# VectorE's walk loops take two chunks a turn instead of four, and GpSimd waits for the store of a slot's rows

**Trace summary.** How to read it: one execution, slowest core, us unless ns; L and a number is a source line. 1 busy time by engine, 2 the same in 40 slices (tenths; PEclk the granted TensorE clock), 3 DMA queues, 4 the chain that set the end, 5 groups by cost and what they waited for, 6 DMA issues and landing times. The chain is left out here.

```text
span 10626.2 us, 119263 instructions
## 1 busy us (share of the span) xinstructions
PE 4018.2 (38%) x20120; PEld 3419.9 (32%) x20121; DVE 3843.2 (36%) x9319; ACT 1435.4 (14%) x3265; POOL 5885.5 (55%) x5941
## 2 busy tenths in 40 slices
PE   1334433333331037753434443333333333333332
PEld 1333322333330026630233333333333333233332
DVE  5335564444441025578511211112132222422224
ACT  1000001111110025567300000000000000000000
POOL 0656775555556740038566666666645665355563
PEclk6555556666665556655666565555555555555555
DMA  1111112333331013310211111111111111111111
GB/s 45 43 40 42 44 34 66 93 93 92 92 92 23 8 43 102 102 50 1 72 52 55 54 53 44 42 43 43 43 46 40 43 42 41 40 41 41 41 42 40
DMA packets 364743, 548.66 MB, mean 52 GB/s; under 512 B 124118, under 2 KB 217130, under 8 KB 364666
## 3 DMA queue, kind: packets, MB, share of 16 engines
q0 software_dynamic: 186368, 330.08, 12.5%
q1 hardware_dynamic: 148346, 190.56, 6.0%
q10 hardware_dynamic: 29952, 27.28, 1.1%
HBM read 448.36 MB, written 99.13 MB: 52 GB/s over the span
## 5 line engine op out<-in xcount | busy, mean ns | idle before, releaser
L713 PE MATMUL PS<-GATHERED,OH 128*128 128x128 f32 (+1 forms) x10240 | 2412.0, 416 | 4071.1 <-issue 1645.8
L713 PEld LDWEIGHTS PS<-GATHERED,OH 128*128 128x128 f32 x10240 | 2139.2, 311 | 4390.3 <-issue 1934.2
L587 POOL DMA_INDIRECT GATHERED<-row_tab,IDX x2496 | 2458.5, 985 | 1848.8 <-issue 1018.0
L587 POOL DMA_INDIRECT GATHERED<-gat_tab,IDX x832 | 785.1, 944 | 754.1 <-DVEq L1685 474.6
L607 POOL DMA_INDIRECT list_dram<-REC_NOW,PLACE_NOW x832 | 958.9, 1152 | 318.6 <-issue 260.9
L587 POOL DMA_INDIRECT GATHERED<-typed_tab,IDX x832 | 839.5, 1009 | 505.9 <-issue 242.6
L587 POOL DMA_INDIRECT GATHERED<-typed_b_tab,IDX x832 | 808.8, 972 | 466.1 <-issue 250.4
L779 PE MATMUL PS<-IDENT,GATHERED 128*128 128x128 f32 x3328 | 586.0, 354 | 942.0 <-DVEq L1685 765.2
L1341 DVE TENSOR_SCALAR OH<-IOTA,DSTF,WF 128x128 f32 x2048 | 604.4, 359 | 920.8 <-issue 901.9
L779 PEld LDWEIGHTS PS<-IDENT,GATHERED 128*128 128x128 f32 x3328 | 541.9, 187 | 986.1 <-issue 984.1
L1357 DVE TENSOR_TENSOR X<-X,PS 128x128 f32 x512 | 146.5, 286 | 1688.1 <-remote 1096.6
(11 more groups left out here) (264 smaller groups left out, 4226.7 us busy)
## 6 DMA issues: line engine op xcount, KB each, us to landing
gat_rows<-GATHERED SPq DMA_DIRECT2D x208, 264.0 KB
GATHERED<-gat_rows SPq DMA_DIRECT2D x208, 264.0 KB
GATHERED<-row_tab,IDX POOLq DMA_INDIRECT x2496
ROWI<-dst_rows ACTq DMA_DIRECT2D x208, 128.0 KB
ROWI<-dst_rows SPq DMA_DIRECT2D x208, 128.0 KB
list_dram<-REC_NOW,PLACE_NOW POOLq DMA_INDIRECT x832
GATHERED<-gat_tab,IDX POOLq DMA_INDIRECT x832
GATHERED<-typed_tab,IDX POOLq DMA_INDIRECT x832
```

What stands on the lines that cost most here:

```text
L587: pool.indirect_dma_start(out=rows, out_offset=None, in_=table, in_offset=bass.IndirectOffsetOnAxis(ap=IDX[:, k:k + 1], axis=0),).then_inc ...
L713: last = mm(bank(to + p)[:, 0:r.shape[1]], onehots_(p, t), r, start=(t == 0), stop=(t == CT - 1))
```

**Timings so far.**

| | before |
|---|---|
| median of 3 runs | 10626.17 us |
| the profiled execution's own time | 10627.99 us |
| its span | 10626.2 us |
| POOL busy | 5885.5 us (55%) |
| PE busy | 4018.2 us (38%) |
| DVE busy | 3843.2 us (36%) |
| ACT busy | 1435.4 us (14%) |
| GpSimd's gathers L587 from `row_tab` (walks l0, l3a, l3b) | x2496, 2458.5 us busy, 1848.8 us idle before them |
| from `gat_tab` (walk g1) | x832, 785.1 us busy, 754.1 us idle before them |
| from `typed_tab` (l2) | x832, 839.5 us busy, 505.9 us idle before them |
| from `typed_b_tab` (l2b) | x832, 808.8 us busy, 466.1 us idle before them |

**Task.**

```python
h = relu(layernorm(x))
# layer 0, hyperbolic:    support = segment_sum(xt[s], r)                 one walk   (l0)
# layer 1, attention:     e = leaky_relu(a_src[src] + a_dst[dst])
                          e_max = segment_max(e, dst)                     the scores' walk (g1)
                          out = segment_sum(xw[src] * alpha, dst)         a walk without gathers (gb)
# layer 2, four types:    for t: segment_sum(xs*m, dst)                   (l2)
                                 segment_sum(xd*m, src)                   (l2b)
# layer 3, two GCN convs: out = segment_sum(h[s] * norm[:, None], d)      (l3a, then l3b)
```

**Change tried.** VectorE's loop body in all walks but gb (`two=True`) holds two chunks instead of four, and the loop runs twice as often: 206 chunks in the loop and the last two behind it in g1, 204 in the loop(s) and the last four behind them in the others. The work done beside the first walk (`count`, `rank`) is done once a turn, on the same bucket as before. With two chunks a turn VectorE can't name the slot `kept[u]` any more, so in g1 its wait for the store goes; GpSimd waits for the store of a slot's rows instead, in each of its gathers' turns, and SyncE adds 16 to each `kept` at the start, so that the first turn passes. The other engines' loops keep four chunks a turn.

```diff
--- before.py
+++ after.py
@@ -501,13 +501,15 @@
             sp.dma_start(gat_tab.rearrange("(b p) f -> p b f", p=P), A3).then_inc(s_stored, 16)
 
             wk = walks["g1"]
+            for u in range(RING):
+                sp.sem_inc(kept[u], 16)
             with sp.Fori(0, NIT) as i:
                 for u in range(RING):
                     hold(sp, wk.gathered[u], 16 * CT * (i + 1))
                     sp.dma_start(gat_rows[bass.ds(RING * i + u, 1)].rearrange("o p f -> p (o f)"),
                                  G[:, u * CT * XW:(u + 1) * CT * XW]).then_inc(kept[u], 16)
             for u in range(RING):
-                sp.wait_ge(kept[u], 16 * NIT)
+                sp.wait_ge(kept[u], 16 * NIT + 16)
 
             def edge_row(c, u):
                 hold(sp, walks["ga"].free, c + 1)
@@ -588,9 +590,11 @@
                                             in_offset=bass.IndirectOffsetOnAxis(ap=IDX[:, k:k + 1], axis=0),
                                             ).then_inc(wk.gathered[u], 16)
 
-            def walk(name, table, width):
+            def walk(name, table, width, saved=False):
                 with pool.Fori(0, NIT) as i:
                     for u in range(RING):
+                        if saved:
+                            hold(pool, kept[u], 16 * i + 16)
                         gather(walks[name], RING * i + u, u, table, width)
 
             def list_batch(i, k):
@@ -624,7 +628,7 @@
             pool.wait_ge(placed, 1)
             list_batches(0, LISTED_EARLY)
             pool.wait_ge(s_stored, 32)
-            walk("g1", gat_tab, XW)
+            walk("g1", gat_tab, XW, saved=True)
             list_batches(LISTED_EARLY, LISTED_BESIDE)
             pool.wait_ge(walks["gb"].added, NCH + 2)
             list_batches(LISTED_BESIDE, NT // (2 * BATCH))
@@ -1383,16 +1387,19 @@
                                 hold(dve, wk.more_sums, before + w + 1)
                                 add(b, p).then_inc(wk.more_added, 1)
 
+                turn = RING if two else 2
+                turns = NCH // turn
+
                 def chunks(i, last_, beside=None, first_=False):
-                    for u in range(RING):
-                        c = RING * i + u
+                    for u in range(turn):
+                        c = turn * i + u
                         p = u % 2
                         if two:
                             prepare(c, u, last_)
                             if not (first_ and u == 0):
                                 add_chunk(c - 1, (u - 1) % RING)
                             ahead(i, c, u, last_)
-                        if not (last_ and u == RING - 1):
+                        if not (last_ and u == turn - 1):
                             if sets == 2:
                                 read(c + 1, 1 - p, table)
                             onehots(c + 1, block_values((u + 1) % sets)[2], 1 - p, weights, column).then_inc(wk.onehot, 1)
@@ -1423,12 +1430,14 @@
                         chunks(j, False)
                 start = 0
                 for n, beside, after in () if two else parts:
-                    with dve.Fori(0, n) as j:
+                    with dve.Fori(0, 2 * n) as j:
                         chunks(j + start, False, beside and (lambda i, u, j=j, beside=beside: beside(j, u)))
                     if after:
                         after()
-                    start += n
-                chunks(NIT - 1, True)
+                    start += 2 * n
+                if not two:
+                    chunks(turns - 2, False)
+                chunks(turns - 1, True)
                 if two:
                     add_chunk(NCH - 1, RING - 1)
                 all_added(wk, 2, table)
@@ -1524,16 +1533,13 @@
             step(v.tensor_copy(BUCKET, BEFORE.bitcast(I32)))
             step(v.memset(ONES, 1.0))
 
-            def bucket(j, u):
-                return 2 * j + u // 2
-
             def same_bucket(k):
                 return v.tensor_scalar(SAME, BUCKET, KCOL[:, bass.ds(k, 1)], None, ALU.is_equal)
 
             def count(j, u):
 
                 if u % 2 == 0:
-                    k = bucket(j, u)
+                    k = j
                     hold(dve, counted, 2 * k + 1)
                     same_bucket(k).then_inc(counted, 1)
                     hold(dve, counted, 2 * k + 2)
@@ -1667,15 +1673,14 @@
                 v.tensor_tensor(dest, dest, SMALL[:, at:at + HEADS], ALU.max).then_inc(done, 1)
 
             def maxima(i, last_):
-                for u in range(RING):
-                    c = RING * i + u
+                for u in range(2):
+                    c = 2 * i + u
                     hold(dve, scores_row, c + 1)
                     hold(dve, mask_ready, c + 1)
                     reduce(u, (u % 2) * HEADS, chain1)
                     more, before, first = block_values(u % 2)
-                    if not (last_ and u == RING - 1):
+                    if not (last_ and u == 1):
                         read(c + 1, 1 - u % 2)
-                    hold(dve, kept[u], 16 * (i + 1))
                     larger(first, (u % 2) * HEADS, chain1, c + 1, max_ready)
                     with others(u % 2):
                         with dve.Fori(0, more) as w:
@@ -1685,9 +1690,9 @@
                     dve.nop(nofuse=True).then_inc(wk.free, 1)
 
             read(0, 0)
-            with dve.Fori(0, NIT - 1) as i:
+            with dve.Fori(0, NCH // 2 - 1) as i:
                 maxima(i, False)
-            maxima(NIT - 1, True)
+            maxima(NCH // 2 - 1, True)
             dve.wait_ge(max_ready, NCH)
             more, before, first = blocks(NCH - 1)
             hold(dve, more_max_ready, before + more + 1)
```

**Outcome.** Change in run time: +0.46%.

| | before | after |
|---|---|---|
| median | 10626.04 us (42 runs, 10587.11 to 10674.07) | 10672.85 us (42 runs, 10637.92 to 10724.25) |
| ratio, 95% interval | | 1.0046 [1.0037, 1.0056] |
| the profiled execution's own time | 10627.99 us | 10607.76 us |
| span | 10626.2 us | 10606.0 us |
| POOL busy | 5885.5 us | 5826.1 us |

The forecast was 9580 us. Nothing of the 1050 us came, and the kernel is 0.46% slower. The profiled execution of after (10607.76 us) is quicker than any of its 42 timed ones, so its trace shows where the time still goes, but not where the 0.46% is.

What follows compares the result with a forecast made beforehand. It took GpSimd's gathers to pace the kernel, with stalls once per turn of VectorE's long loop body. Three quarters of 1415.7 us of waits, 1050 us, off 10626 gave about 9580 us, range 9300 to 9950.

Steps and rivals of the forecast that it cites:

- the 1050 us: Whole kernel: the gain forecast, three quarters of GpSimd's 1415.7 us of waits for VectorE.
- GpSimd paces the walks, 20 us for four chunks at the least: Walks: a gather costs GpSimd 0.94 us and 0.30 us behind it, so 832 gathers take at least about 1032 us.
- VectorE's stall is a cost paid once in a turn of the long body: l3b and scores' walk: instructions brought in again each turn; VectorE idles 5.34 us in l3b, 11.08 us in scores' walk.
- 1415.7 us of waits, three quarters come back: GpSimd's waits for VectorE, 941.1 + 474.6 us, go if two chunks fit; three quarters taken, 1050 us.
- The quarter held back: Walks: not all waits return, as VectorE still needs some 19 us for four chunks with weights and pays twice the branches.
- The store's wait on GpSimd costs nothing, or some tens of us: Scores' walk: GpSimd comes to a slot three chunks (15 us) after it was filled; given nothing, or some tens of us.
- The way to the other side, a stall at every backward branch and 12,040 us: VectorE's loops: every backward branch stalls or short body doesn't fit; 1415.7 us doubles; slower by over 0.5% given 0.06.

Runs made afterwards that it cites:

- the two pacings: Against the kernel before, GpSimd writes a column and waits for it in all walks but the first: once a chunk, 10349.76 us; after every second gather, 10717.98 us.

**Why the prediction was wrong.**

The prediction was 9580 us, 10% faster; the kernel took 10672.85 us against 10626.04, a ratio of 1.0046 [1.0037, 1.0056]. That lies within 0.5%, an outcome to which the prediction had given a chance of 0.03.

**The main cause: the stalls that the change was to remove aren't paid per turn of VectorE's loop. They come when GpSimd has issued its gathers back to back for a while.** Then many register and branch instructions of VectorE, ScalarE, SyncE and now and then TensorE take 0.7 or 1.4 us in place of 0.02 to 0.2 us. The change leaves GpSimd's gathers as they were, so it leaves the stalls: in the trace of before VectorE has 734 such long instructions, after the change 687. None of the 734 is among the 5445 register and branch instructions for which GpSimd had issued fewer than six transfers in the 12.5 us before, and 353 are among the 866 with ten or eleven. With VectorE's loops left as before and GpSimd held up once a chunk, so that a chunk's gathers took it 5.73 us instead of 5.0, there were 168, and the kernel took 10349.76 us, a ratio of 0.9684 [0.9609, 0.976]. A slower producer made the kernel faster, and no consumer's loop had changed.

Step by step:

- **"GpSimd paces the walks, 20 us for four chunks at the least"**: right as a floor, never reached. The gaps between its gathers are still 0.30 us where it doesn't wait. The landing of the rows isn't what keeps a walk from it: at the start of walk l3b ScalarE finds a chunk landed 2.7 us after its fourth gather was issued, 6.5 us after the first, and the ring has 20 us. What keeps it from the floor is that the engines behind the gathers stall for longer than the rest of the ring can cover: in l3b VectorE's queue is slow for 12 us, and GpSimd then stands 7.96 us.
- **"VectorE's stall is a cost paid once in a turn of the long body"**: the step that failed, and the whole forecast hung on it. With two chunks a turn GpSimd waits 910.3 us in 250 waits for the slots that VectorE frees in the walks that sum the rows; with four it was 941.1 us in 232; with eight a turn in four of the walks 936.2 us in 245, of them 51 in a walk that has only 26 turns. The eight-chunk kernel took 10647.72 us, 1.0018 [1.0005, 1.0031]. By the Trainium skill ("Runtime: NRT & Kernel Launch", Instruction fetch mechanics) a taken branch out of the two blocks of instructions that an engine holds stalls it. That may be so, but no run here shows a stall that comes with the turns.
- **"1415.7 us of waits, three quarters come back"**: they didn't, 1370.7 us stayed. That they could be won in part was right: with GpSimd held up once a chunk 499.7 us were left. The kernel kept 307 us of that (10656.99 to 10349.76 us), since GpSimd itself gave up 0.73 us a chunk for it. The quarter held back rested on 19 us for VectorE's four chunks, which no row shows; in the kernel held up once a chunk they took at most 23.8 us in l3a and l3b, with GpSimd's own pace at 22.9.
- **"The store's wait on GpSimd costs nothing, or some tens of us"**: right. Moved alone it gave 10610.27 us, 0.9992 [0.9975, 1.0008].
- **The way to the other side, a stall at every backward branch and 12,040 us**: it rested on the same reading and fell with it.

Why I read it so: the ring has four slots and the loop had four chunks, so whatever comes once round the ring also comes once a turn, here every 27.7 us. The trace of before held two things against it. In the walk without gathers (gb), whose loop body is the longest of all, VectorE has no long instruction from 3886 us, when GpSimd's list writes of that stretch end, to its end. And in the last 407 us of the first walk GpSimd issued 278 gathers, one per 1.47 us, and VectorE had one long instruction.

**What stays open.** What exactly must come together isn't shown. The number issued lately isn't enough: in l3a and l3b 486 of VectorE's 1020 register instructions with nine or more transfers in the last 12.5 us were long, in l2 none of 352. The unbroken run may count for more than the number: with exactly nine, 168 of 577 were long in l3a and l3b before, and 15 of 2214 when GpSimd paused once a chunk. Pacing changes the run and the rate together, and no run separates them. Nor is it shown which part of the chip is short. In the scores' walk and in l2 VectorE's gaps hold no long instruction of its own: there it waits for others. In g1 ScalarE's 202 long instructions went to 79 and 0 under the two pacings, and the walk from 28.97 to 27.74 and 25.69 us for four chunks; that these are what VectorE waited for is inferred from this. In l2 TensorE has gaps such as this one, in which its queue has no record at all:

```profile
6242.58 2.08 PE L713 MATMUL PS<-GATHERED,OH 128*128 128x128 f32 x8 [13.82 <-issue]
```

And the 0.46% that the change costs isn't explained. The store's half doesn't carry it, which leaves the loops: VectorE runs 638 more register and branch instructions (16816 against 16178). But the kernel with eight chunks a turn runs 335 fewer and was 0.18% slower too, so their number alone doesn't decide.

**What to carry to other kernels.**

A stall that comes once per loop turn may as well come once per round of a buffer ring, when both have the same length: look for a loop in the trace with another length, or one without the suspected traffic, before believing either. Where "idle <- issue" is long, look at the durations of the queue's own register instructions; if those of several engines grow together, the cause lies outside their programs. Before a latency is read from two kinds of records, check against an instruction that waited for the transfer that both are on one clock. A producer that runs ahead without limit can slow its consumers: here a pause of 0.73 us a chunk gained about 3%, and two of them a chunk lost 0.7%.

**What the runs showed of the hardware.**

- A gather of 128 rows starts its first DMA packet 1.66 us after the start of GpSimd's record of it (median before and after; 1.65 us in the kernels paced once a chunk and after every second gather), which is 0.71 us after the end of that record of 0.94 us. Its last packet starts at 2.19 us before and 2.12 us in those two. The Trainium skill ("DMA: Bandwidth & Descriptors", Specifications) has about 1 us to the first byte for a transfer issued from GpSimd; the trace agrees in size, with 0.71 us or 1.66 us by where one begins to count.
- When such gathers have followed one another every 1.25 us for a while, many register, branch and semaphore instructions on the queues of four other engines take 0.7 us, or 1.4 us. They are back to normal within some 3 us after GpSimd stops: in l3b of the kernel before, its last gather ended at 9442.3 us and the last long instruction at 9445.1.
- In the paced walks, with a pause of 0.73 us after every four gathers GpSimd never issues more than nine in 12.5 us, with one after every two never more than eight. VectorE has 49 and 0 long instructions in l3a and l3b together, against 636 with runs that reach ten and eleven.
